# Who adds the first masks and evicts the first turned tiles, and the order at the start of the last stage

## The edit

Units 0 to 5 get their mask from PE; after them every fourth unit does, as before. Turned tiles 0 to 24 are all evicted by ScalarE; from tile 25 on three of five are, as before. GpSimd's program no longer adds the masks of units 0 and 1 ahead of the last two inverse roots of the first stage. On VectorE the low part of the first turned input of the last stage (`turn_l(0)`) comes ahead of the last copy of contexts and its denominators, not behind them.

```diff
+ALONE, BY_PE = 25, 6
...
 def evac_on_act(n):
-    return n % 5 in ON_ACT
+    return n < ALONE or n % 5 in ON_ACT
...
 def evacs(n):
 
-    full, rest = divmod(n + 1, 5)
-    a = full * len(ON_ACT) + sum(i < rest for i in ON_ACT)
+    full, rest = divmod(max(n + 1 - ALONE, 0), 5)
+    a = min(n + 1, ALONE) + full * len(ON_ACT) + sum(i < rest for i in ON_ACT)
     return a, n + 1 - a
...
 def on_pool(u):
-    return u % 4 != 3
+    return u >= BY_PE and u % 4 != 3
...
 def masks(u, half):
 
-    return 2 * (u - u // 4) + half + 1
+    return 2 * sum(on_pool(i) for i in range(u)) + half + 1
...
             drain(norms2(0))
+            turn_l(0)
             while at < N + 40:
                 attention(at)
                 at += 1
-            turn_l(0)
...
             first_stage()
-            nextm, at = 2, 0
-            add_mask(0)
-            add_mask(1)
+            nextm, at = 0, 0
             root(rs[0], mv[0], 1e-12, (v_var1, B), g_rs1)
```

## The program it belongs to

```python
h = gelu(x @ Wi[e] + bi[e]);  r = h @ Wo[e] + bo[e] + x
x = layernorm(r) * gamma[e] + beta[e]

x = ln(x) * (1 + scale) + shift              # scale, shift from the timestep
q, k, v = heads(x @ Wq + bq), heads(x @ Wk + bk), heads(x @ Wv + bv)
scores = q @ k.T / 4 + attention_bias        # 8 x 16 x 512 x 512
scores = where(src_mask, -inf, scores)       # mask is the same for all heads
x = x + softmax(scores) @ v @ Wo + bo
h = ln(x) * g2 + beta2
out = x + gelu2(h @ W1 + b1) @ W2 + b2
```

## Where the time went without the edit

| what | before |
|---|---|
| time, median of three | 1100.34 us |
| profiled execution: its time / its span | 1098.3 us / 1096.5 us |
| busy PE / VectorE / ScalarE / GpSimd | 1015.8 / 863.6 / 792.6 / 653.9 us |
| masks added by GpSimd (line 1421), half a unit each | 192, mean 2154 ns |
| eviction of a turned tile by ScalarE (line 775) / by VectorE (line 1218) | 307, mean 595 ns / 205, mean 686 ns |
| exponent of a tile on ScalarE (line 889) | 512, mean 721 ns |
| mask product on PE (line 632), 270 to 400 us | 16, mean 383 ns |
| attention's first scores on VectorE / first up product of the last stage | 265.44 us / 881.94 us |

### One profiled run, no edit

One profiled execution on the slowest core, in us unless ns is written; L12 is line 12 of the kernel. 1 busy time (PEld: TensorE's weight loads), 2 busy tenths in 40 slices (PEclk: granted clock), 3 DMA queues, 4 the chain that ended last, 5 costly groups with the idle time before them and its releaser, 6 DMA issues.

```text
span 1096.5 us, 19355 instructions
## 1 busy us (share of the span) xinstructions
PE 1015.8 (93%) x6842; PEld 757.7 (69%) x6916; DVE 863.6 (79%) x1960; ACT 792.6 (72%) x1281; POOL 653.9 (60%) x327
## 2 busy tenths in 40 slices
PE   5999999997499889999999999999999889999998
PEld 4878988886366455655556555565656679999997
DVE  5599999999988778988888888888888665555553
ACT  6755557753489779999998999989989544444443
POOL 3566676766565676898877877768868132222210
PEclk9999999998799999999999999999999989999999
DMA  8747778769489999999998989989896131111001
GB/s 240 271 146 240 247 254 290 274 243 387 177 298 396 365 350 335 351 327 338 331 359 315 319 303 340 358 325 341 306 327 226 39 116 59 58 58 40 20 20 39
DMA packets 102897, 269.44 MB, mean 246 GB/s; under 512 B 7426, under 2 KB 63490, under 8 KB 86290
## 3 DMA queue, kind: packets, MB, share of 16 engines
q1 hardware_dynamic: 102802, 268.21, 68.9%
HBM read 217.57 MB, written 50.61 MB: 245 GB/s over the span
## 4 chain that ended last, share of the span: by engine, by line
PE 50%; ACT 17%; DVE 13%; issue 7%; DMA 6%; POOL 5%; SPq 1%; DVEq 0%; POOLq 0%; ACTq 0%
PE psH L535 12%; PE psT L645 9%; PE psO L535 9%; ACT t_bt L889 9%; PE psV L658 7%; DMA t_bt<-in_fside_Bx16xSxS 5%; ACT t_pt L775 5%; PE psS L634 4%; POOL t_bt L1421 4%; PE psQ L535 3%; DVE t_x L1021 2%; PE psA L535 2%; DVE t_x L1026 1%; PE psS L632 1%; PE psX L687 1%
## 5 line engine op out<-in xcount | busy, mean ns | idle before, releaser
L1421 POOL TENSOR_TENSOR t_bt<-t_bt,t_mb 128x1024 f32<-128x1024 f32 x192 | 407.4, 2154 | 128.6 <-DMA t_bt<-in_fside_Bx16xSxS 128.6
L1208 DVE CUSTOM_DVE_ANT_0 t_bt<-psS,t_bt 128x512 f32<-128x512 f32 x512 | 339.0, 686 | 82.7 <-PE psS L634 55.4
L889 ACT ACTIVATE t_bt<-t_bt,t_nm 128x512 f32<-128x512 f32 x512 | 352.2, 721 | 38.6 <-DVE t_nm L1208 38.6
L645 PE MATMUL psT<-t_idf,t_bt 128*128 128x128 f32 x2048 | 311.6, 275 | 16.0 <-ACT t_bt L889 11.3
L645 PEld LDWEIGHTS psT<-t_idf,t_bt 128*128 128x128 f32 x2048 | 250.4, 141 | 82.8 <-ACT t_bt L889 32.4
L775 ACT ACTIVATE t_pt<-psT 128x512 f32<-128x512 f32 x307 | 182.5, 595 | 32.5 <-PE psT L645 29.6
L634 PE MATMUL psS<-t_ks,t_qs 128*128 128x512 bf16 x462 | 176.9, 383 | 17.6 <-DVE t_nm L1208 14.4
L1218 DVE COPY t_pt<-psT 128x512 f32<-128x512 f32 x205 | 140.6, 686 | 1.4 <-PE psT L645 1.4
L658 PE MATMUL psV<-t_pt,t_vs 128*17 128x512 f32 x1024 | 135.0, 601 | 1.0 <-ACT t_pt L775 0.9
L634 PEld LDWEIGHTS psS<-t_ks,t_qs 128*128 128x128 bf16 x512 | 49.8, 97 | 102.7 <-DVE t_nm L1208 88.6
L1355 POOL TENSOR_SCALAR t_crs<-t_cmv 128x4 f32<-128x4 f32 x8 | 4.2, 520 | 145.1 <-DVE t_cmv L1013 145.1
(11 more groups left out here) (170 smaller groups left out, 2053.0 us busy)
## 6 DMA issues: line engine op xcount, KB each, us to landing
t_bt<-in_fside_Bx16xSxS SPq DMA_DIRECT2D x128, 1024.0 KB, 7.1
sc_qk<-t_parts SPq DMA_DIRECT2D x32, 768.0 KB, 6.6
t_qs<-sc_qk SPq DMA_DIRECT2D x16, 1024.0 KB, 9.5
t_ks<-sc_qk SPq DMA_DIRECT2D x16, 1024.0 KB, 12.3
t_wo_f<-in_L_cond_Wo SPq DMA_DIRECT2D x8, 1024.0 KB, 7.6
sc_qk<-t_parts SPq DMA_DIRECT2D x16, 512.0 KB, 7.4
t_wi_f<-in_L_cond_Wi SPq DMA_DIRECT2D x7, 1024.0 KB, 5.1
sc_v<-t_v SPq DMA_DIRECT2D x8, 544.0 KB, 7.6
```

The lines of the kernel that those rows point to most:

```text
L645: ins = e.transpose(psT[turned_bank(n)][:, kk, :], bt[u % NB][:, t, kk * 128:(kk + 1) * 128], idf[:, :])
L889: e.activation(p, p, ACT.Exp, bias=nm[:, n % 16:n % 16 + 1], scale=-1.0).then_inc(a_exp, 1)
L1208: e.tensor_tensor_reduce(bt[u % NB][:, t, :], s, bt[u % NB][:, t, :], -1.0, 3.0e38, ALU.add, ALU.min, nm[:, n % 16:n % 16 + 1]).then_inc(v ...
L1421: e.tensor_tensor(bt[u % NB][:, hs, :], bt[u % NB][:, hs, :], mb[b % 2][:, hs, :], ALU.add).then_inc(g_M, 1)
```

## On the chip

| what | before | after |
|---|---|---|
| time, median of six runs each, taken together | 1100.14 us | 1084.58 us (1082.58 to 1088.32) |
| profiled execution: its time / its span | 1098.3 / 1096.5 us | 1084.52 / 1082.7 us |
| busy PE / VectorE / ScalarE / GpSimd | 1015.8 / 863.6 / 792.6 / 653.9 us | 1017.5 / 841.2 / 797.5 / 630.1 us |

A forecast was written before the change was run, and what follows sets the result against it. VectorE was taken to bound the start, PE and ScalarE to be busy behind it, PE to bound the last stage. 10 - 3.5 + 2.5 = 9 us gave 1091 us, range 1086 to 1097.

The forecast's parts named there:

- The first hold-up: Start of attention, VectorE: scale-and-subtract operations slowed beside the first two units' masks; 3.5 us of this loss counted as gain.
- the products of the first stage must end before the next residual: Start of attention: a reason why part of the 13 us lost on VectorE would stay.
- The second hold-up and two evictions: Start of attention, VectorE: 5 us from scale-and-subtracts slowed by GpSimd, plus 1.4 us from two turned tiles no longer evicted there.
- That part of the loss stays: Start of attention: not all 13 us lost on VectorE come back, since GpSimd still splits the parts there.
- The charge for the work added to PE and ScalarE: Busy stretch behind the start: 20 mask products and ten evictions, partly in idle time and overlapping, cost 3.5 us.
- The price of one mask product: Busy stretch behind the start: 383 ns per mask product on PE, up to 7.7 us for 20.
- The rival: Saturated DMA stretch absorbs the start's gain, PE pays 7.7 us of masks; with the end's 2.5 us, 1105.5 us; slower 0.04.
- The new order at the end: Start of last stage: first low part waits only for the turn and its copy; PE starts about 2.5 us earlier.

## Looking back

### Why the prediction named the cause and undersized it

The main cause of the gain is that GpSimd's mask adds held up VectorE at the start of attention, where VectorE is the bound. With the masks of the first six units moved from GpSimd to PE and nothing else changed, the kernel took 0.9877 of its time before, and the whole change 0.9857; with the whole change in and idle adds of the same size given back to GpSimd, it took 0.9989, and VectorE's four scale-and-subtract operations were at 9.01 us again instead of 3.38.

The spans fell by 13.8 us where the forecast sum was 9. Term by term, from the two traces:

- **The first hold-up, beside the masks of units 0 and 1: counted 3.5 us, measured 4.2.** The last residual of the first stage starts at 260.10 instead of 264.31 us. The step "the products of the first stage must end before the next residual" was right: after the change this operation waits 1.12 us for PE.
- **The second hold-up and two evictions: counted 6.4 us, measured 7.2.** The low part that follows the last norm starts at 289.94 instead of 301.37 us, 11.4 in all. The forecast left out the small operations between its rows. One of them, 4 elements per partition, went from 2.08 to 0.17 us: what is lost is a wait per held-up instruction, not per element. That part of the loss stays was right: the pair of 4.34 us still took 4.33, beside the splits of the parts.
- **The charge for the work added to PE and ScalarE: counted 3.5 us, measured none at the end.** This is the step that failed: a loss inside one stretch was carried to the end of the kernel. The lead was 11.4 us at that low part, 10.5 us at 344 us, and 12.5 us at the end of the first norm of the last stage (863.38 against 875.85 us): about 0.9 us was paid on the way, and more than that came back, so the lead grew by 1.1 instead of falling by 3.5. With the ten evictions alone the same shows larger: that kernel was 3.05 us late at 344 us and 0.19 us late at 413 us, and took 0.9989 of the time before. Between the two points its chain of waits passes through the stores of the parts and two bias loads, 32 us in all. Why the lag shrinks there is not shown.
- **Where the charge was read.** It came from the stretch from 320 to 340 us, with ScalarE busy 18.79 of 20 us. The products of units 0 to 2 (12 of 20) and six of the ten evictions fall ahead of it: before the change, ScalarE was busy 6.71 us from 280 to 300 and 15.26 us from 300 to 320, PE 4.56 and 18.62. After the change ScalarE is busy 12.14 and 19.49 us there, so this room was used up. The kernel with everything in and idle adds given back to GpSimd took 0.9989, with the new order of the last stage alone it took 0.9987: the added work cost about 0.2 us in the end, give or take 1.5.
- **How far the growth of 1.1 us can be trusted.** It is partly chance of the two executions that were profiled. From 400 to 420 us the granted clock was 0.93 before the change and 1.00 after it, and the kernel with only the order changed, which up to the last stage is the kernel before, was itself 0.85 us late at 344 us and 0.59 us late at 413. Neither hides a loss of 3.5 us.
- **The price of one mask product was too high as well.** 383 ns is the time from the start to the end of one product, and products overlap: in the chain after the change most mask products take 0.21 to 0.23 us (0.43 us at 290 us, where the granted clock was 0.50, 1.2 GHz). Twenty are then about 4.4 us, not 7.7.
- **The rival, that the saturated transfers would absorb the start's gain while PE pays 7.7 us, did not come about.** A bias load that landed behind the stores of the parts at 371.50 us landed at 360.25 us after the change: the transfers moved with the work that releases them.
- **The new order at the end: counted 2.5 us, measured 1.3.** The first up product started 2.2 us earlier, counted from the end of the norm before it: at 867.24 us against 881.94, less the 12.5 us of lead. But the denominators, now later, hold the division and the store of the last context, and the load of the third sequence's context stands behind that store in the queue. It landed at 876.27 us, when PE had been idle for 0.55 us. With this order alone the kernel took 0.9987 of its time (0.9977 to 0.9997), which 2.5 us would fit as well; that something is given back is shown by the wait, its size only by the traces (1.3 us here, 1.8 us with the order alone). The forecast followed the chain to the first up product and not to what the moved operations release.

4.2 + 7.2 + 1.1 + 1.3 = 13.8 us. Had the charge been left out and the end been 1.3, the forecast's own terms would have given 11.2 us.

The Trainium skill, "SBUF — State Buffer", section "Who interferes with whom", states that VectorE and GpSimd share one pair of ports as an exclusive lock, that whoever issues first holds it for the whole instruction, and that VectorE contends for it with two SBUF inputs or in its two-port modes, not with at most one SBUF input outside those. This case agrees: the score add, which reads PSUM and one SBUF tile, takes 0.68 us beside GpSimd's adds as without them, while a 128x256 operation with two SBUF tensors takes 2.1 to 2.4 us instead of 0.4. The operation of 4 elements, which has a single SBUF input, waited as well; by the page it would have to be in a two-port mode, which no row shows, nor the lock itself.

### What to carry to other kernels

Where VectorE is the bound, look at what GpSimd does beside it, and compare the same VectorE operation in moments when GpSimd is busy and idle: the difference, times the instructions that meet it, is what moving GpSimd's work is worth, small instructions included. Charge added work from the stretch into which it falls, by what that engine has idle there and by the pace of a pipelined product rather than its length; then ask whether a later stretch with another limit gives the loss back. Here a lag of 3.05 us was down to 0.19 us some 70 us later. When an operation is moved back in an engine's order, follow what it releases, through the queue that serves it, up to the next wait of the bound engine.

### What the runs showed of the hardware that was not expected

The hold-up goes by instruction: with GpSimd's splits and adds back to back, four VectorE operations of 0.44 us needed 9.01 us, and each ended just behind one GpSimd instruction of 2.3 us (a split and three adds). It also hid in the chain of the kernel before, as 1.56 us of "issue" ahead of the first low part. The timeline there shows what it was, VectorE and then GpSimd:

```profile
876.24 2.13 DVE L1229 TENSOR_TENSOR t_den<-t_cr,t_na 128x64 f32<-128x64 f32 x1
...
878.98 1.67 DVE L1231 TENSOR_TENSOR t_den<-t_den,t_na 128x64 f32<-128x64 f32 x1
...
875.93 2.35 POOL L1454 TENSOR_TENSOR t_x<-t_x,t_rb 128x1024 f32<-128x1024 f32 x1 [1.78 <-DVE t_hl L1026]
878.24 2.34 POOL L1450 TENSOR_TENSOR t_rin<-t_rin,t_rb 128x1024 f32<-128x1024 f32 x1
```

The last product of the denominators, 64 elements per partition, took 1.67 us while GpSimd added, and 0.22 us after the change, when GpSimd had finished. Part of the gain at the end is thus the same hold-up escaped; how large a part no run separates.
